# A decoder megakernel: two engines share the weight-fold copies, four output products change banks, and four small loads are issued earlier

### What is the reference?

```python
# delta rule, per head, chunks of 64 in the reference (the kernel uses chunks of 128)
qkvz = layernorm(x) @ W_qkvz ;  ba = layernorm(x) @ W_ba
mixed = silu(conv4(q, k, v));  beta = sigmoid(b);  g = -exp(A_log) * softplus(a + dt_bias)
M = tril(beta * exp(G_t - G_s) * k k^T, -1);  Tinv = inverse(I + M)     # G = cumsum(g)
u = Tinv (beta v) - Tinv (beta exp(G) k) S ;  o = A u + q exp(G) S ;  S = exp(gC) S + k^T u
x = x + (rmsnorm(o * silu(z)) * norm_weight) @ W_out                    # the "head" products
# latent cross-attention: the products of weights alone, which the kernel forms ahead ("fold")
q_r = x @ Wq.T -> w_kc_q -> W_qr -> W_kr      # folded to one matrix wfold per head
out = ctx -> w_kc_kv -> Wo                    # folded to one matrix wouts per head
kv_rope = kv * cos + rotate_half(kv) * sin
```

### What was edited?

Fold copies: in the last round ScalarE copies the fold product of a level's FILL place at the start of that level, ahead of the level's two `y` copies, where it did it behind them; the product in the `pad` place of each level (f4 1, f1 2, f2 2, f3 2, f4 3) is copied by VectorE behind the level's two subtractions, with a semaphore of its own. Head products: the five empty places of RING now stand ahead of the four `head` jobs, so that these take banks 4, 5, 6, 7 instead of 7, 0, 1, 2. Loads: the four loads of the gates are issued in the first block, ahead of the 2 MB and the 1 MB load (dn_w, dn_wz).

```diff
-        start(nc, m, d["x"], d["ident4"], lambda sp: sp.dma_start(w[:], d["dn_w"][0]).then_inc(s_w, 16))
         def fetch(sp):
             first_gates.fetch(sp)
+            sp.dma_start(w[:], d["dn_w"][0]).then_inc(s_w, 16)
             sp.dma_start(wz[:], d["dn_wz"][0]).then_inc(s_wz, 16)
-        layer_norm(nc, m, norm, range(C), fetch)
+        start(nc, m, d["x"], d["ident4"], fetch)
+        layer_norm(nc, m, norm, range(C))
...
-    TAIL += [("xt", 1, h) for h in range(GR)] + [("out", 1)] + [("head", j) for j in range(J)]
+    TAIL += [("xt", 1, h) for h in range(GR)] + [("out", 1)]
...
-    RING += [("pad", TOP + n) for n in range(-len(RING) % 8)]
+    RING += [("pad", TOP + n) for n in range(-(len(RING) + J) % 8)] + [("head", j) for j in range(J)]
...
# ScalarE, rest(): level loop
+                        elif l in FILL:
+                            fold.scalar(act, FOLDS[FILL[l]], bank_of(FILL[l]))
                         for c in range(C):
                             src = pair_of(("y", l, c))
...
-                        if not more and 1 <= l < TOP - 1:
-                            fold.scalar(act, FOLDS[FILL[l]], bank_of(FILL[l]))
-                            fold.scalar(act, FOLDS["pad", l], bank_of(("pad", l)))
...
-                    if not more:
-                        fold.scalar(act, FOLDS[FILL[TOP - 1]], bank_of(FILL[TOP - 1]))
-                        fold.scalar(act, FOLDS["pad", TOP - 1], bank_of(("pad", TOP - 1)))
...
# VectorE, rest(): level loop
                         ahead(2 * l + 2, 2 * l + 3)
+                        if last_round(e):
+                            fold.copy(dve, FOLDS["pad", l], bank_of(("pad", l)), nc.vector.tensor_copy)
...
+    MOVED = [("f4", 1), ("f1", 2), ("f2", 2), ("f3", 2), ("f4", 3)]
...
+    def wait_copied(self, eng, job):
+        side = job in self.MOVED
+        eng.wait_ge(self.s_copied[side], self.COPIES[side].index(job) + 1)
...
+    def copy(self, eng, job, bank, move):
+        b, (kind, n) = self.m.bank, job
+        eng.wait_ge(self.s_done, self.done(job))
...
+            last = move(self.wouts[:, 2 * n:2 * n + 2, :], b[:, bank, :].rearrange("p (i n) -> p i n", i=2))
+        last.then_inc(self.s_copied[job in self.MOVED], 1)
```

More of the change, by code:

```diff
@@ L1327 @@
             ("f4", 2), ("f3", 2), ("f1", 3), ("f4", 3), ("f2", 3), ("kv", 0), ("f3", 3), ("kv", 1)]
-    COPIES = [j for j in JOBS if j[0] != "kv"]
+    MOVED = [("f4", 1), ("f1", 2), ("f2", 2), ("f3", 2), ("f4", 3)]
+    COPIES = [[j for j in JOBS if j[0] != "kv" and j not in (("f4", 1), ("f1", 2), ("f2", 2), ("f3", 2), ("f4", 3))], MOVED]
     def __init__(self, nc, m, d, hold, w_room, raw_room):
@@ L1334, in __init__ @@
         self.LAST = LEN - (self.LT - 1) * P
-        self.s_done, self.s_copied, self.s_kv = (m.sem(f"fold_{n}") for n in ("done", "copied", "kv"))
+        self.s_done, self.s_kv = m.sem("fold_done"), m.sem("fold_kv")
+        self.s_copied = [m.sem(f"fold_copied_{n}") for n in ("act", "dve")]
         self.s_low, self.s_rot, self.s_tab, self.s_sine = (m.sem(f"fold_{n}") for n in ("low", "rot", "tab", "sine"))
@@ L1356, in done @@
         return self.JOBS.index(job) + 1
-    def copied(self, job):
-        return self.COPIES.index(job) + 1
+    def wait_copied(self, eng, job):
+        side = job in self.MOVED
+        eng.wait_ge(self.s_copied[side], self.COPIES[side].index(job) + 1)
     def wait_read(self, pe, job):
@@ L1364, in wait_read @@
         else:
-            pe.wait_ge(self.s_copied, self.copied(job))
+            self.wait_copied(pe, job)
     def fetch_low(self, sp):
@@ L1389, in fetch_rest @@
     def fetch_rest(self, sp):
-        sp.wait_ge(self.s_copied, self.copied(("f4", 0)))
+        self.wait_copied(sp, ("f4", 0))
         self.fetch_wide(sp, 1)
-        sp.wait_ge(self.s_copied, self.copied(("f3", 0)))
+        self.wait_copied(sp, ("f3", 0))
         self.fetch_square(sp, 2)
@@ L1395, in fetch_rest @@
         self.fetch_table(sp, self.table, "sinT", self.cuts[0], self.s_sine)
-        sp.wait_ge(self.s_copied, self.copied(("f4", 1)))
+        self.wait_copied(sp, ("f4", 1))
         self.fetch_wide(sp, 2)
@@ L1400, in fetch_rest @@
         self.fetch_table(sp, self.swap, "swT", self.cuts[1], self.s_tab)
-        sp.wait_ge(self.s_copied, self.copied(("f3", 1)))
+        self.wait_copied(sp, ("f3", 1))
         self.fetch_square(sp, 3)
@@ L1404, in fetch_rest @@
         self.fetch_table(sp, self.table, "sinT", self.cuts[1], self.s_sine)
-        sp.wait_ge(self.s_copied, self.copied(("f4", 2)))
+        self.wait_copied(sp, ("f4", 2))
         self.fetch_wide(sp, 3)
@@ L1436, in tensor @@
             pe.wait_ge(self.s_square[n % 2], 16 * (n // 2) + 16)
-            pe.wait_ge(self.s_copied, self.copied(("f1", n)))
+            self.wait_copied(pe, ("f1", n))
             for i, h, c in heads:
@@ L1443, in tensor @@
         elif kind == "f3":
-            pe.wait_ge(self.s_copied, self.copied(("f2", n)))
+            self.wait_copied(pe, ("f2", n))
             for i, h, c in heads:
@@ L1456, in tensor, with scalar @@
         last.then_inc(self.s_done, 1)
-    def scalar(self, act, job, bank):
-        nc, b, (kind, n) = self.nc, self.m.bank, job
-        act.wait_ge(self.s_done, self.done(job))
+    def copy(self, eng, job, bank, move):
+        b, (kind, n) = self.m.bank, job
+        eng.wait_ge(self.s_done, self.done(job))
         if kind == "f1":
             rows = self.rows(2 * n)
-            nc.scalar.activation(self.f1A[:], b[:, bank, 0:4 * L].rearrange("p (c n) -> p c n", c=4), ACT.Copy)
-            last = nc.scalar.activation(self.f1B[rows], b[rows, bank, 4 * L:8 * L].rearrange("p (c n) -> p c n", c=4), ACT.Copy)
+            move(self.f1A[:], b[:, bank, 0:4 * L].rearrange("p (c n) -> p c n", c=4))
+            last = move(self.f1B[rows], b[rows, bank, 4 * L:8 * L].rearrange("p (c n) -> p c n", c=4))
         elif kind == "f2":
-            last = nc.scalar.activation(self.f2[:], b[:, bank, 0:4 * L].rearrange("p (c n) -> p c n", c=4), ACT.Copy)
+            last = move(self.f2[:], b[:, bank, 0:4 * L].rearrange("p (c n) -> p c n", c=4))
         elif kind == "f3":
-            last = nc.scalar.activation(self.wfold[:, 2 * n:2 * n + 2],
-                                        b[:, bank, :].rearrange("p (i k n) -> p i k n", i=2, k=KD), ACT.Copy)
-        else:
-            last = nc.scalar.activation(self.wouts[:, 2 * n:2 * n + 2, :], b[:, bank, :].rearrange("p (i n) -> p i n", i=2),
-                                        ACT.Copy)
-        last.then_inc(self.s_copied, 1)
+            last = move(self.wfold[:, 2 * n:2 * n + 2], b[:, bank, :].rearrange("p (i k n) -> p i k n", i=2, k=KD))
+        else:
+            last = move(self.wouts[:, 2 * n:2 * n + 2, :], b[:, bank, :].rearrange("p (i n) -> p i n", i=2))
+        last.then_inc(self.s_copied[job in self.MOVED], 1)
+    def scalar(self, act, job, bank):
+        self.copy(act, job, bank, lambda dst, src: self.nc.scalar.activation(dst, src, ACT.Copy))
     def gpsimd(self, pool):
```

### Where does the old version spend its time?

How to read it: one execution, slowest core, us unless ns; L and a number is a source line. 1 busy time by engine, 2 the same in 40 slices (tenths; PEclk the granted TensorE clock), 3 DMA queues, 4 the chain that set the end, 5 groups by cost and what they waited for, 6 DMA issues and landing times. The chain is left out here.

```text
span 807.9 us, 16514 instructions; the slowest of 8 cores (794.4 to 807.9 us)
## 1 busy us (share of the span) xinstructions
PE 694.8 (86%) x6804; PEld 529.9 (66%) x6804; DVE 440.9 (55%) x941; ACT 325.8 (40%) x725; POOL 186.2 (23%) x189
## 2 busy tenths in 40 slices
PE   1969988888879898898888579999999997788998
PEld 1748777777858677777687355566656894445665
DVE  0659776886859677742234576666565144232111
ACT  1853552146332363222232366666566114432222
POOL 1004004410343004422114123333233002221111
PEclk9989999899998899896789799999999996857999
DMA  6050020202011021614200730000000494000700
GB/s 190 14 211 1 3 107 1 107 3 106 1 64 45 3 81 51 195 34 135 93 2 1 268 85 1 1 2 1 1 2 1 130 346 173 1 0 1 278 15 7
DMA packets 11162, 55.71 MB, mean 69 GB/s; under 512 B 2576, under 2 KB 4240, under 8 KB 6864
## 3 DMA queue, kind: packets, MB, share of 16 engines
q1 hardware_dynamic: 10944, 54.39, 19.7%
q10 hardware_dynamic: 144, 0.26, 0.1%
HBM read 54.46 MB, written 0.13 MB: 68 GB/s over the span
## 5 line engine op out<-in xcount | busy, mean ns | idle before, releaser
L1163 DVE SCALAR_TENSOR_TENSOR dn_ct<-dn_raw,dn_cw,dn_ct 128x256 f32<-128x256 f32 x192 | 88.5, 527 | 1.9 <-ACT dn_ct L988 1.7
L1642 POOL TENSOR_SCALAR mla_prob<-mla_prob,mla_rec 128x1601 f32<-128x1601 f32 x32 | 51.4, 1605 | 119.7 <-DVE mla_rec L1714 119.7
L709 PE MATMUL bank<-xnT,dn_w 128*128 128x256 f32 x256 | 68.0, 421 | 1.8 <-issue 1.0
L1690 DVE TENSOR_REDUCE mla_nh<-bank 128x1 f32<-128x800 f32 x64 | 60.5, 986 | 10.6 <-PE bank L1572 10.3
L709 PEld LDWEIGHTS bank<-xnT,dn_w 128*128 128x128 f32 x256 | 52.2, 211 | 11.1 <-issue 1.4
L1572 PE MATMUL bank<-mla_rot,mla_q 64*128 64x400 f32 (+1 forms) x256 | 54.8, 536 | 2.8 <-DVE mla_q L1560 1.6
L977 ACT ACTIVATE dn_raw<-bank 128x512 f32<-128x512 f32 x32 | 18.9, 596 | 94.5 <-PE bank L709 76.1
L1238 DVE TENSOR_TENSOR dn_Ec<-bank,dn_masks 128x512 f32<-128x512 f32 x40 | 26.2, 687 | 53.9 <-PE bank L806 53.8
L1606 PE MATMUL bank<-mla_PT,mla_kv 128*64 128x256 f32 (+1 forms) x416 | 51.1, 386 | 2.0 <-ACT mla_cT L1654 2.0
L1666 ACT ACTIVATE mla_prob<-bank,mla_nm 128x800 f32<-128x800 f32 x32 | 29.8, 930 | 56.0 <-DVE mla_nm L1693 56.0
L1588 PE MATMUL bank<-ident,mla_prob 128*128 128x128 f32 x384 | 48.2, 273 | 2.6 <-DVE mla_PT L1703 2.6
(11 more groups left out here) (273 smaller groups left out, 1430.0 us busy)
## 6 DMA issues: line engine op xcount, KB each, us to landing
moe_ring<-in_m_w SPq DMA_DIRECT2D x16, 1152.0 KB, 15.1
dn_w<-in_dn_w SPq DMA_DIRECT2D x4, 2048.0 KB, 8.5
dn_wz<-in_dn_wz SPq DMA_DIRECT2D x4, 1024.0 KB, 6.7
dn_wo<-in_dn_wo SPq DMA_DIRECT2D x4, 1024.0 KB, 5.9
fold_square<-in_mla_square SPq DMA_DIRECT2D x4, 768.0 KB, 5.2
fold_wide<-in_mla_wide SPq DMA_DIRECT2D x4, 640.0 KB, 4.1
fold_low<-in_mla_low SPq DMA_DIRECT2D x1, 1536.0 KB, 7.2
ffn_gate<-in_f_gate SPq DMA_DIRECT2D x1, 1024.0 KB, 6.5
```

Source lines behind the costliest of these rows:

```text
L709: last = nc.tensor.matmul(m.bank[:, bank, SEQ * a:SEQ * a + SEQ], w[:, k, 2 * hf + a, HW * ch:HW * ch + HW], m.xnT[:, k, :], start=(k == 0 ...
L1163: t.scalar_tensor_tensor(out=ct[s][:, ch, j], in0=raw[:, ch, j, i:i + SEQ], scalar=cw[s][:, j, ch, i:i + 1], in1=ct[s][:, ch, j], op0=ALU. ...
L1642: self.nc.gpsimd.tensor_scalar(self.prob[:, u % 2, :], self.prob[:, u % 2, :], self.rec[:, u % 2:u % 2 + 1], 1.0, ALU.mult, ALU.mult).then ...
L1690: nc.vector.tensor_reduce(self.nh[:, u % 2, half:half + 1], m.bank[:, 2 * half:2 * half + 2, 0:width], mybir.AxisListType.XY, ALU.max, neg ...
```

### How long did it take before?

| quantity | us |
|---|---|
| median of 3 runs (lowest, highest) | 807.48 (803.55, 812.51) |
| the profiled execution's own time | 809.69 |
| its span, slowest core (fastest core) | 807.9 (794.4) |
| busy in the span: PE, DVE, ACT, POOL | 694.8, 440.9, 325.8, 186.2 |
| first delta projection on PE starts | 20.57 |
| norm weight (dn_nw): issued, from issue to landing | 11.84, 10.2 |
| inversion of the last round: first `turns`, end of the last level's products | 354.07, 412.87 |
| last `head` sum of the last round ends | 446.91 |

### Faster or slower?

The edit saved 2.5% of the run time.

The kernel after takes 788.58 us (median; lowest 787.44), the kernel before in the same comparison 808.03 us. The ratio is 0.9754, 95% interval 0.9715 to 0.9793: 19.9 us less (16.7 to 23.0).

A forecast was written before the change was run, and what follows sets the result against it. The prediction took a chain of short products and their readers as the bound, so that waits count nearly whole: 8.5 us for fold copies, 5 for heads and 1 for the start make 14.5, from 807.5 to 793 us, range 785 to 801.

The forecast's parts named there:

- Fold copies: Last inversion, levels 2 to 6: TensorE's five bank waits behind ScalarE's late copies, 9.3 us in all; 8.5 us counted as gain.
- a few us more: Last inversion: stretches at the lower clock may vanish, for a few us more, or grow; not in the sum.
- Head banks: Three passages up to the first level: k starts 2 to 3 us earlier, the first level about 1.8; 5 us in all.
- Loads: Kernel start: 0.5 us ahead of VectorE's gate chain and one table load that delayed the exponential go; 1 us.

### Why the total was in the range while its parts were not

**The main cause.** The gain of 19.9 us comes mostly from splitting the fold copies: with that part alone the kernel took 794.75 us against 809.05 (ratio 0.9832, 0.979 to 0.9875), and the mean of the eight cores fell by 16.0 us, from 801.4 to 785.4. In the profiles of the whole change 16.2 us went in the last round: the inversion (from X0, its start value, to T6, the first copy of its last level) took 49.2 us instead of 62.4, and the stretch from there to the head sums 30.8 instead of 33.8 (medians of the cores). About half of that is waits that went, the other half matmuls that ran at the higher clock.

**Fold copies: right mechanism, half the size.** The prediction counted TensorE's five bank waits behind ScalarE's late copies and took 8.5 us of their 9.3 (less the 0.5 us that it left to the last level, 8.8 would be the sum). TensorE's idle time in the two stages fell by (8.0 - 0.9) + (3.0 - 1.8) = 8.3 us, as counted. The other 7.9 us are busy time, from 54.4 + 30.8 to 48.3 + 29.0 us for the same matmuls, and that is the clock. Before, the granted clock from X0 to T6 was 0.72 in the median core, with 24.5 us in a row at 0.51 on core 6; after, it was 0.82, and 1.00 instead of 0.925 from there on. The prediction said that stretches at the lower clock might vanish and give "a few us more", and left it out of the sum; that is the term that was mis-sized.

The waits prolong the lower clock: when TensorE repeated products of its own in them, and ScalarE's copies stayed where they were, the clock of the inversion was 0.83 and the inversion lasted 57.5 us instead of 62.4, with 192 matmuls more. One fold product in the middle of it (the second f3, 16 matmuls; 2.00 us at full speed) took 3.67 us on all eight cores before, on one with the repeats, on none after. The Trainium skill, "TensorE: Matmul & The Clock Gate", Part 1, states that "the default state is throttled, and activity releases the throttle". The trace with the repeats agrees: more matmuls in the same waits, and the clock of the inversion was 0.83 instead of 0.72. But the waits do not explain each fall: in the kernel after, TensorE fell to the lower clock for 6.9 us after it had been busy for 9.83 of 10.20 us, and for 6.8 us after 3.40 us without a gap (core 3). What sets off a fall stays open. Shortening the waits was not enough: with ScalarE's order changed alone they were 0.91, 2.05 and 1.64 us in levels 2 to 4 (core 0), that product still took 3.67 us on seven cores, and the time fell by 2.2 us (ratio 0.9973).

**Head banks: the step that failed.** The prediction took 5 us: TensorE would start k, qk, kk and v 2 to 3 us earlier and keep most of that lead up to the first level. Alone, the new banks changed nothing in the time (ratio 1.0003, 0.9972 to 1.0035). The k transposes did start 3.4 us earlier, but the v transposes take banks 1 to 4, of which `a` products hold 1 to 3 until VectorE's scans have read them and k holds 4 until VectorE has written kd, and the next products wait for VectorE's AT and MT; where VectorE had no gap (core 4, round 1 to 2) the first level started 0.2 us earlier. VectorE needs 12.8 us from a round's first scan to X0 by itself, and the passages before took 13.3 to 14.0 us in the median, so that 0.5 to 1.2 us each could be had there. Each reader on that way could be read off the ring's order and the rows before. On top of the fold split the same banks were worth about 3 us of the mean (785.4 to 782.5 us) and moved the ratio from 0.9832 to 0.977, with intervals that just touch. The granted clock rose with them both times (0.9104 to 0.9153 alone, 0.9222 to 0.9308 on top). Why the same banks gave time in one case and none in the other was not settled.

**Loads: predicted 1 us, none seen.** The prediction took 0.5 us from VectorE's gate chain, which would start when the norm weight lands, and 0.5 us from a table load of ScalarE. With the four small loads issued earlier alone the ratio was 1.0013 (0.997 to 1.0056) and the mean 801.4 us against 801.2, with a standard error of 0.9: 1 us can be neither shown nor excluded. The timeline of the kernel after (core 3) shows where the 5 us by which the gates' logits (L275) came earlier went:

```profile
10.87 1.94 PE L275 MATMUL bank<-dg_w,xnT 128*128 128x64 f32 x8 [1.19 <-PEq L89]
...
16.13 7.05 PE L709 MATMUL bank<-xnT,dn_w 128*128 128x256 f32 x24 [3.32 <-DMA dn_w<-in_dn_w]
20.10 0.23 DVE L296 TENSOR_TENSOR dg_t<-bank,dg_dt 128x64 f32<-128x64 f32 x1 [11.27 <-DMA dn_nw<-in_dn_nw]
...
25.68 1.06 ACT L977 ACTIVATE dn_raw<-bank 128x512 f32<-128x512 f32 x2
```

The logits run at 10.87 us instead of 16.06 on this core; then TensorE waits for dn_w and VectorE's chain for the norm weight, which starts it at 20.10 us (before: 19.77). That wait was predicted. The first copy of a projection (L977) came at 25.68 instead of 26.14 us, and in the median of the cores the first scan did not move (54.8 and 55.0 us).

**The sum.** 8.5 + 5 + 1 = 14.5 us was predicted, 19.9 measured. In the mean of the cores the parts, each put on top of the one before, gave 16.0 for the fold copies, 2.9 for the heads and 0.3 for the loads. That a first term of half the size and a second one that fails alone landed in the range is luck; the total was no proof of the parts.

### What carries over to other kernels?

On an engine that is busy otherwise, a wait can cost twice: by its length, and by the lower clock that it prolongs for everything around it. So price waits of TensorE together with the granted clock of their stretch, not by their length alone. A lead on one engine is worth only what the next reader leaves of it: follow every bank up to the next point where the stage is measured before it is counted. And a copy that frees a bank belongs ahead of work that is not waited for, or on an engine that is idle at that time. Here the first alone gave 2.4 us of the mean, both together 16.0; the second alone was not run.

### What did the runs show of the hardware that was not expected?

TensorE fell to 0.51 of full speed for 24.5 us while it was busy for 20.04 of them, and no single wait of its matmuls in the stretch was longer than 2.34 us. More work (192 matmuls) made the inversion 4.9 us shorter in the median core. The slowest core hides this: with those matmuls the mean of the eight cores fell by 2.6 us while the time of the slowest did not. And the clock also falls on a TensorE that is not idle: in the kernel after it went to 0.50 for 6.8 us right behind 3.40 us in which it was busy throughout.
